# Routing one half step earlier in the second attention, and four buffers for the last tiles of the expert stage

**Profile.** How to read it: one execution, slowest core, us unless ns; L and a number is a source line. 1 busy time by engine, 2 the same in 40 slices (tenths; PEclk the granted TensorE clock), 3 DMA queues, 4 the chain that set the end, 5 groups by cost and what they waited for, 6 DMA issues and landing times. The chain is left out here.

```text
span 1707.6 us, 34743 instructions
## 1 busy us (share of the span) xinstructions
PE 1373.4 (80%) x11604; PEld 1094.9 (64%) x11605; DVE 1128.2 (66%) x2705; ACT 814.2 (48%) x1587; POOL 977.9 (57%) x922
## 2 busy tenths in 40 slices
PE   5978976778877799999999999960298887888790
PEld 3678963555654577776777776640288777877780
DVE  6665772898775546878788797872144455666674
ACT  3334532444543355656656565440166655555550
POOL 4577774656653111355555555677277776676772
PEclk9999987889999899999999999985599998999995
DMA  9987652599980000011111111286666688888865
GB/s 277 288 268 220 193 185 60 170 257 266 268 213 27 26 2 2 26 57 57 60 61 60 60 63 51 72 299 189 207 184 194 201 272 265 270 288 279 269 207 172
DMA packets 194101, 281.23 MB, mean 165 GB/s; under 512 B 28580, under 2 KB 160305, under 8 KB 191671
## 3 DMA queue, kind: packets, MB, share of 16 engines
q1 hardware_dynamic: 145446, 155.12, 32.8%
q0 software_dynamic: 34560, 84.30, 14.0%
q10 hardware_dynamic: 13968, 40.11, 7.3%
HBM read 137.66 MB, written 152.25 MB: 170 GB/s over the span
## 5 line engine op out<-in xcount | busy, mean ns | idle before, releaser
L2357 POOL DMA_INDIRECT y_rows<-se_ys,se_yidx x320 | 320.0, 1000 | 150.8 <-issue 108.0
L1522 POOL DMA_INDIRECT x_slots<-wide,a_sidx x256 | 257.3, 1005 | 72.6 <-issue 71.9
L1511 POOL TENSOR_TENSOR flat<-flat,a_rs 128x512 f32<-128x512 f32 x64 | 69.8, 1091 | 256.8 <-DVE a_rs L2004 256.8
L2379 PE MATMUL ps<-ident,se_xs 128*128 128x128 f32 x640 | 90.5, 288 | 132.3 <-DMA se_xs<-x_slots 115.9
L2379 PEld LDWEIGHTS ps<-ident,se_xs 128*128 128x128 f32 x640 | 75.8, 148 | 153.1 <-issue 143.5
L2390 PE MATMUL ps<-se_xsT,se_up 128*128 128x128 f32 x1280 | 167.3, 288 | 0.0
L2390 PEld LDWEIGHTS ps<-se_xsT,se_up 128*128 128x128 f32 x1280 | 160.9, 204 | 0.1
L2424 ACT COPY se_up<-w_up 128x256 f32 x320 | 105.9, 402 | 102.3 <-issue 101.8
L2491 DVE TENSOR_SCALAR se_ys<-ps,se_tail 128x256 f32<-128x256 f32 x160 | 70.0, 479 | 126.1 <-DMA y_rows<-se_ys,se_yidx 97.6
L2402 PE MATMUL ps<-wide,se_hT 128*128 x640 | 152.1, 381 | 0.1
L2402 PEld LDWEIGHTS ps<-wide,se_hT 128*128 128x128 f32 x640 | 116.4, 192 | 12.9 <-issue 0.5
(11 more groups left out here) (350 smaller groups left out, 3463.6 us busy)
## 6 DMA issues: line engine op xcount, KB each, us to landing
x_slots<-wide SPq DMA_DIRECT2D x50, 1032.0 KB, 14.4
se_xs<-x_slots SPq DMA_DIRECT2D x80, 516.0 KB
se_got<-y_rows ACTq DMA_DIRECT2D x64, 512.0 KB
wide<-x_slots SPq DMA_DIRECT2D x20, 516.0 KB, 5.5
e_xr<-in_x SPq DMA_DIRECT2D x16, 512.0 KB, 5.8
w_up<-in_up SPq DMA_DIRECT2D x8, 1024.0 KB, 17.9
wide<-in_down SPq DMA_DIRECT2D x5, 1024.0 KB, 10.9
y_rows<-se_ys,se_yidx POOLq DMA_INDIRECT x320
```

Source lines behind the costliest of these rows:

```text
L1511: pool.tensor_tensor(pn[:, m % 2].rearrange("p j h k -> p h j k"), sc[:, m % 2, :, :, 0:S], rs[:, m % 2].rearrange("p (h j) -> p h j", h=2 ...
L1522: pool.indirect_dma_start(out=x_slots, out_offset=bass.IndirectOffsetOnAxis(ap=sidx[:, r % 2, t, k_:k_ + 1], axis=0), in_=stage[:, t, k_, ...
L2357: pool.indirect_dma_start(out=y_rows, out_offset=bass.IndirectOffsetOnAxis(ap=yidx[:, (w - 2) % TR, b:b + 1], axis=0), in_=ys[:, w % 2, b, ...
L2379: last = pe.transpose(ps[:, b // 2, (b % 2 * C + c) * P:(b % 2 * C + c + 1) * P], xs[:, w % XR, b, c * P:(c + 1) * P], ident[:])
```

**Timings so far.**

| | us |
|---|---|
| median of three runs | 1705.99 |
| the profiled execution, its own time | 1709.44 |
| its span in the trace | 1707.6 |
| busy: PE, DVE, POOL, ACT | 1373.4, 1128.2, 977.9, 814.2 |
| second attention, half steps | 562 to 1101 |
| leftovers of routing and scatters | 1099 to 1208 |
| experts, first scatter to last | 1238 to 1679 |
| last four tiles summed and stored | 1680 to 1707.6 |

**Computes.**

```
# second attention: layernorm, 16 heads of 64, one shared key/value head, a null key, bias and causal mask
sim = q @ k.T + bias;  sim = where(causal_mask, neg, sim);  attn = softmax(sim)
out = layernorm(attn @ v @ Wo)                       # = z, the input of the routed experts

# routed experts: E = 64 in 8 groups, K = 8 chosen per token
scores = sigmoid(z @ router_w.T);  sfc = scores + correction_bias
group_scores = top2 of each group, summed;  the 4 best groups stay
tidx = top_k(masked sfc, 8);  tw = 2.5 * scores[tidx] / sum
out = sum over the 8 of tw * (relu(z @ up_w[e])**2 @ down_w[e]) + shared expert
x = x + out
```

**Change tried.** In the attention, the ages move. Scores, selection, positions and staging come one or two half steps earlier, and a block's 32 scatters are issued in six half steps (6, 6, 5, 5, 5, 5) from age 10 instead of in eight half steps of four from age 11.

In the experts' stage, PE does D before T and U in turns 0 to 3 (in effect 2 and 3, the first that have a D). And the last four tiles leave the half-tile pipeline: after its last turn (now 84) ACT waits for all scatters, then loads each tile whole (1 MB) into a buffer of its own, made from `xsT`, `up`, `xs` and `got`, and DVE sums it in four instructions.

```diff
-                def send(r, i):
-
-                    t = i // 2
-                    if i % 2 == 0:
-                        pool.wait_ge(w_staged, r * TPB + t + 1)
-                        pool.wait_ge(z_staged, r * TPB + t + 1)
-                    for k_ in range(K2 // 2 * (i % 2), K2 // 2 * (i % 2 + 1)):
+                SENT_UP_TO = (0, 6, 12, 17, 22, 27, TPB * K2)
+
+                def send(r, w):
+
+                    for n in range(SENT_UP_TO[w], SENT_UP_TO[w + 1]):
+                        t, k_ = n // K2, n % K2
+                        if k_ == 0:
+                            pool.wait_ge(w_staged, r * TPB + t + 1)
+                            pool.wait_ge(z_staged, r * TPB + t + 1)
                         pool.indirect_dma_start(
...
-                        if 11 <= age < 11 + HB:
-                            send(r, age - 11)
+                        if 10 <= age < 10 + len(SENT_UP_TO) - 1:
+                            send(r, age - 10)
...
-                    elif age in (7, 9, 11, 12):
-                        stage_z(r, (7, 9, 11, 12).index(age))
+                    elif age in (7, 8, 9, 10):
+                        stage_z(r, (7, 8, 9, 10).index(age))
...
                 def route_first(r, age, st):
                     if age == 2:
                         center_z(r, st)
-                    elif age == 6:
+                    elif age == 5:
                         choose_groups(r, st)
-                    elif age == 8:
-                        slots_of_blocks(r, st)
                     elif age == 12:
                         add_shared(r, 1)
 
                 def route(r, age, st):
                     if age == 3:
                         z_features_1(r)
+                    elif age == 4:
+                        scores_of(r, st)
                     elif age == 5:
-                        scores_of(r, st)
+                        choose(r, st)
                     elif age == 6:
-                        choose(r, st)
+                        weigh(r, st)
                     elif age == 7:
-                        weigh(r, st)
                         take_ranks(r)
-                    elif age == 9:
+                        slots_of_blocks(r, st)
+                    elif age == 8:
                         slots_of_rows(r, st)
                         slot_indices(r)
+                    elif age == 9:
+                        stage_weights(r, 0, st)
                     elif age == 10:
                         add_shared(r, 0)
-                        stage_weights(r, 0, st)
+                        stage_weights(r, 1, st)
                     elif age == 11:
-                        stage_weights(r, 1, st)
-                    elif age == 12:
                         stage_weights(r, 2, st)
                         stage_weights(r, 3, st)
...
+                LAST = BT // P
+                last_tiles = [buf.rearrange(f"{form} -> p ({form[2:]})")[:, 0:K2 * D].rearrange("p (k d) -> p k d", k=K2)
+                              for buf, form in ((xsT[:], "p w b c q"), (up[:], "p w b c m"), (xs[:], "p w b r"),
+                                                (got[:], "p h k d"))]
...
-                    plain(NG, HOLD + HALVES + 1)
+                    plain(NG, HOLD + HALVES - LAST * 2 + 1)
...
                     def turn(n, w, q, live, u):
+                        def rows_down():
+                            # the lines of D, which stood behind U
+                        ahead = isinstance(n, int) and n < TR
+                        if ahead:
+                            rows_down()
                         if live(0):
...
+                        if not ahead:
+                            rows_down()
...
-                    store(NT - 2, HALVES - 2)
-                    store(NT - 1, HALVES)
+                    for done in y_out[0] + y_out[1]:
+                        act.wait_ge(done, NG // 2 * 32)
+                    for i in range(LAST):
+                        if i >= 2:
+                            act.wait_ge(summed, HALVES - LAST * 2 + i - 3)
+                        act.dma_start(last_tiles[i], yv[NT - LAST + i].rearrange("p h k d -> p (h k) d")
+                                      ).then_inc(last_in[i][0], 16)
+                    for i in range(-2, LAST):
+                        store(NT - LAST + i, HALVES - LAST * 2 + i + 1 if i >= 0 else HALVES - LAST * 2 + 2 * i + 2)
...
+                    for i in range(LAST):
+                        landed, before = last_in[i]
+                        got_, tile, v = last_tiles[i], NT - LAST + i, HALVES - LAST * 2 + i
+                        dve.wait_ge(landed, before + 16)
+                        dve.tensor_tensor(got_[:, 0:4], got_[:, 0:4], got_[:, 4:8], ALU.add).then_inc(joined, 1)
+                        dve.wait_ge(joined, HALVES - LAST * 2 + 2 * i + 1)
+                        dve.tensor_tensor(got_[:, 0:2], got_[:, 0:2], got_[:, 2:4], ALU.add).then_inc(joined, 1)
+                        dve.wait_ge(joined, HALVES - LAST * 2 + 2 * i + 2)
+                        dve.wait_ge(added, v)
+                        dve.tensor_tensor(part[:], got_[:, 0], got_[:, 1], ALU.add).then_inc(summed, 1)
+                        dve.wait_ge(summed, v + 1)
+                        dve.tensor_tensor(acc[:, tile, :], part[:], acc[:, tile, :], ALU.add).then_inc(added, 1)
```

More of the change, by code:

```diff
@@ L2299, in slot_experts @@
                 block = ph.enter_context(nc.Block())
-                LAG = 2
+                LAST = BT // P
+                last_tiles = [buf.rearrange(f"{form} -> p ({form[2:]})")[:, 0:K2 * D].rearrange("p (k d) -> p k d", k=K2)
+                              for buf, form in ((xsT[:], "p w b c q"), (up[:], "p w b c m"), (xs[:], "p w b r"),
+                                                (got[:], "p h k d"))]
+                last_in = [(x_in[0], NG // XR * 16), (x_in[1], NG // XR * 16),
+                           (here[0], (NT - LAST) * 16), (here[1], (NT - LAST) * 16)]
                 def experts_of(eng, regs, g):
@@ L2372, in turn @@
                     def turn(n, w, q, live, u):
+                        def rows_down():
+                            if live(2):
+                                g = n - 2
+                                e = experts_of(pe, regs, g)
+                                pe.wait_ge(h_ready, g + 1)
+                                if isinstance(g, int) and g == 0:
+                                    pe.wait_ge(wd_in, (-(-EARLY // WCOLS) + FREED_BY_TILE + 1) * 16)
+                                for side, (free_, full) in enumerate(((y_act, ya_ps), (y_dve, yb_ps))):
+                                    wait(pe, free_, g - 1)
+                                    for b in range(2 * side, 2 * side + 2):
+                                        last = pe.matmul(y_bank(w, side)[:, (b % 2) * D:(b % 2 + 1) * D],
+                                                         hT[:, w % 2, b, :],
+                                                         w_dn[:, bass.ds(e[b], 1), :].rearrange("p o n -> p (o n)"),
+                                                         start=True, stop=True)
+                                    last.then_inc(full, 1)
+                        ahead = isinstance(n, int) and n < TR
+                        if ahead:
+                            rows_down()
                         if live(0):
@@ L2440, in turn @@
                             last.then_inc(y_act, 1)
-                        if u is not None and not (isinstance(u, int) and u >= HALVES):
+                        if u is not None and not (isinstance(u, int) and u >= HALVES - LAST * 2):
                             act.nop(nofuse=True)
```

**Forecast.** PE bounds the second attention, POOL the leftovers and the experts' stage until 1384 us, neither after. -2.5 - 9.2 + 2.4 - 6.5 = -15.8 takes the profiled 1709.44 to 1693.6; the median, 3.45 lower, is 1690.2 us, range 1682 to 1700.

**Effect.** The edit saved 1.1% of the run time.

The changed kernel took 1685.35 us (median of five runs, 1684.65 to 1695.35) against 1705.99 us: a ratio of 0.989, with a 95% interval of 0.986 to 0.992, or 18.8 us less (13.6 to 23.9). The forecast was 1690.2 us. The profiled execution is the longest of the five, 1695.35 us with a span of 1693.6; against the profile before, it is only 14 us shorter.

| us | before | after | difference |
|---|---|---|---|
| first to last normalisation of the second attention | 537.1 | 534.5 | -2.6 |
| leftovers, to the last scatter into `x_slots` | 108.6 | 98.8 | -9.8 |
| from there to SP's loads for the experts | 10.9 | 9.5 | -1.4 |
| to the first scatter into `y_rows` | 19.2 | 20.3 | +1.1 |
| first to 9th scatter into `y_rows` | 10.3 | 11.2 | +0.9 |

A forecast was written before the change was run, and what follows sets the result against it.

The forecast's parts named there:

- Attention, -2.5: Second attention: 0.25 us won per block, 1.5 in six blocks, and 1.0 in the last block; together -2.5 us.
- What I charged for the fifth half step: Attention, half step of `scores_of`: 0.2 us a block charged for blocks where `scores_of` does not fit in time.
- the margin of 0.23: Attention, fifth half step: next scores read by 942.25, PE wants them at 942.48, so `scores_of` fits by 0.23 us.
- the cover that I named for "nothing": Attention: POOL normalises up to 2.6 us later, costed at nothing because it runs a half step ahead of PE's use.
- Leftovers, -9.2: Behind the last normalisation: ten scatters fewer save 12.9 us, POOL waits 3.7 for block 6's staging; net -9.2 us.
- Rival B: Leftovers: staging takes POOL's place, tile 0 of block 6 comes no sooner, POOL waits 7.9 us: 1694.4; chance 0.1.
- First turns, +2.4: Experts' turns 2 and 3: D waits for U's square; 1.4 us before POOL's first scatter plus 1.0 left in turn 3.
- Rival D: Experts' first turns cost nothing and attention gives back all its waits: 1682.1 us; chance 0.08.
- The end, -6.5: Last four tiles: four 1 MB loads in flight replace eight rounds; 6.8 us sooner, taken as -6.5 for ACT's queue.
- "DVE alone" (-8.9): Bound for the last four tiles: -8.9 us where DVE's summing alone sets the end.
- Rival C: At the end, the four loads share the engines and land together at 1695.4: 1699.5 us in all; chance 0.09.
- Rival A: Attention's fifth half step: DVE late, PE waits and its clock can fall; 33.6 us in seven blocks: 1723.8; chance 0.07.

The follow-up runs named there:

- four_sends: The changed kernel with four scatters per half step over eight half steps from age 10; timed 14.0 us less than the kernel before.
- five_steps: The changed kernel with a block's scatters in five half steps (7, 7, 6, 6, 6) instead of six; timed 0.0 us against the kernel before.
- tail_only: The kernel before with only the last four tiles loaded whole in four loads; timed 5.8 us less than the kernel before.
- no_ahead2: The same kernel as no_ahead, run on another chip beside the changed kernel; timed 18.0 us less than the kernel before.
- no_ahead: The changed kernel without D ahead of T and U; timed 19.0 us less than the kernel before.

**Why the prediction was right, and where only its sum was.**

**Attention, -2.5.** Seven profiles with the new order and six-step scatters took 535.7 us on average (534.4 to 538.0), three with the old order 538.1 (537.1 to 539.5): -2.4. The sum is right by luck, as the errors of its terms cancel. By blocks, from PE's transposes: the five middle blocks took 72.55 us each before and 71.84 after, so each gives 0.7, not 0.25. The two waits of 0.41 and 0.45 for the shift are gone, and the new one is there, 0.55 for the forecast 0.4. What I charged for the fifth half step was not due: PE does not wait there in any middle block (the last row below); the margin of 0.23 held. And I had missed a third wait of the old order, for ACT's copy in `z_features_0` (line 1835, now 1837), which went from 1.14 to 0.69 us. The middle blocks of before and after:

```profile
926.93 1.99 PE L1632 MATMUL ps<-w_up 128*128 128x256 f32 x8 [1.14 <-ACT flat L1835]
```
```profile
906.79 0.40 PE L1557 MATMUL ps<-w_up 2*128 2x260 bf16 x2 [0.55 <-DVE flat L1994]
925.20 1.99 PE L1634 MATMUL ps<-w_up 128*128 128x256 f32 x8 [0.69 <-ACT flat L1837]
940.75 0.40 PE L1557 MATMUL ps<-w_up 2*128 2x260 bf16 x2
```

The last block has the other sign: forecast -1.0, measured +1.3 (57.3 us on average of three before, 58.6 of seven after, from its first transposes to the end of the last normalisation). Most of that is not PE's or DVE's path but POOL's queue: with six steps the last normalisation stands behind five scatters and starts 1.74 us after its sum is ready, before 0.09. In the kernel after:

```profile
1093.22 0.20 DVE L2006 RECIPROCAL a_rs<-a_rs 128x8 f32<-128x8 f32 x1
```
```profile
1095.16 1.06 POOL L1511 TENSOR_TENSOR flat<-flat,a_rs 128x512 f32<-128x512 f32 x1
```

Up to that sum the last block took 56.1 us before and 55.8 after: -0.3 for the forecast -1.0. The 1.7 us are scatters that the leftovers would else have held. In four_sends the normalisation starts 0.5 us after its sum.

Of the work that was to leave the path, some comes back onto it. The weights of block 5's tiles 2 and 3 now fall together into one half step that is shorter here than in a middle block (7.4 us for 9.15), and the shift behind them is late:

```profile
1071.78 0.69 DVE L2166 TENSOR_REDUCE wide<-flat 128x8 f32<-128x512 f32 x1
1072.50 0.70 DVE L1994 TENSOR_TENSOR flat<-ps,w_up 128x520 f32<-128x520 f32 x1
```
```profile
1073.26 0.40 PE L1557 MATMUL ps<-w_up 2*128 2x260 bf16 x2 [1.20 <-DVE flat L1994]
1076.45 3.20 PE L1664 MATMUL ps<-flat,wide 128*128 128x512 f32 x4
1088.67 0.66 PE L1574 MATMUL ps<-ident,flat 128*128 128x128 f32 x4 [1.67 <-POOL flat L1511]
```

After that wait TensorE runs partly at the lower clock (3.20 us for what takes 1.94; granted 0.86 over that half step). Then PE waits for POOL's normalisation, whose sum on DVE came behind the choice of the groups: the cover that I named for "nothing" is gone in this one block. four_sends has both waits as well (1.42 and 1.79 us), so they go with the new ages and not with the density. In the middle blocks the cover held: POOL normalises up to 2.1 us later, and at least 2.1 us are left before PE needs it.

**Leftovers, -9.2.** Right in size and mechanism. Mean of six profiles 99.3 us, of three with the old order 108.7: -9.3. 74 scatters, one wait before block 6 (3.15 us in three of the six, 4.53 in the others, 3.7 forecast), none before block 7. Its cause is DVE's staging, started before the last output tile as I had it. Rival B, a wait of 7.9, would have given 103.5 and is out. That staging can take POOL's place is what five_steps shows, where POOL waits 8.46.

**First turns, +2.4.** Mis-sized: +1.3. Both D wait bare for the square, as forecast. Of the 1.0 left over between the groups 0.9 is there (a gap of 1.24 us against 0.30). The 1.4 us before the first scatter are not: the means differ by 0.3, within a spread of 2.5. That start hangs on SP's loads, and one D more or less in front is small against them. Rival D, nothing at all, is wrong by the 0.9 (and its 1682.1 took off 2.9 where "nothing" is 2.4).

**The end, -6.5.** Mis-sized: -9.6 on average (29.3 us in three profiles, 19.7 in nine). In the pair of the earlier trace rows and the profile after, landing to end went from 27.8 to 19.05, 2.0 us less than the 21 that I named, and the 0.3 that I had added for ACT's queue was not needed either. The first load was issued 0.1 us after the last scatter's landing instead of 0.4 and took 4.9 us, 5 forecast; the next three additions came 3.0 us apart instead of 3.4; a tile took DVE 2.8 instead of 3.2, as the addition of 1024 numbers lasts 1.23 us and not twice 0.69. Landings and DVE are within 0.2 us a tile of each other, so neither "DVE alone" (-8.9) nor my -6.5 is quite it. Rival C is out: the second and third tile were there when DVE came to them, and the last was 0.47 us late. The Trainium skill ("DMA: Bandwidth & Descriptors", section on the anatomy of one DMA) would have put the last landing 11.6 us after the first issue; the trace has 13.9 (1674.65 to 1688.55) and doesn't bear it out. The section gives its figures for one DMA issued by GpSimd, and these are four issued by ACT.

**Sum.** -2.4 - 9.3 + 1.3 - 9.6, by the unrounded means -20.1, against the forecast -15.8. The difference is the end's 3.1 and the first turns' 1.1. Whether the times would have shown either sum is another matter: -15.8 lies inside all intervals of the kernel after, too.

**Rival A** did not happen in the change, by its own margin: 0.2 us in each middle block. five_steps took it away and lost 17.4 us in the attention, half of the price of 33.6 that I had set.

**What to carry to other kernels.**

Where one engine sets a stretch by a count of equal instructions, moving some of them under another engine's stretch pays at their full spacing, until the work that feeds the next ones becomes late; look for that point first (here between 74 and 70 left). Moving a producer earlier without moving the consumer that frees its buffer turns the buffer into a wait on the engine that fills it. And a part that only reorders (D ahead) should be timed by the stage it touches, since a stage elsewhere that swings by 10 us hides it in the time of the whole.

**What was not expected of the hardware.**

**The same wait, with and without a fall of the clock.** In block 1 PE waits 2.45 us at one place, in the old order and the new. In the kernel before, the matmuls that follow ran at full clock; in tail_only, whose attention is the same code, the first of them did not. The same holds of no_ahead2 and no_ahead, which are one kernel. The two kernels in this order:

```profile
630.45 0.38 PE L1555 MATMUL ps<-w_up 2*128 2x260 bf16 x2 [2.45 <-DVE flat L1992]
631.39 2.00 PE L1632 MATMUL ps<-w_up 128*128 128x256 f32 x8
633.22 3.62 PE L1592 MATMUL ps<-w_up,flat 128*128 128x256 f32 x16
```
```profile
631.68 0.38 PE L1555 MATMUL ps<-w_up 2*128 2x260 bf16 x2 [2.45 <-DVE flat L1992]
632.72 3.53 PE L1632 MATMUL ps<-w_up 128*128 128x256 f32 x8
```

It costs 1.7 us where it happens (the half step takes 11.56 us instead of 9.87), in eight of the thirteen profiles, of both orders. The granted clock of the kernel after was 0.50 from 632 to 634 us. The Trainium skill ("TensorE: Matmul & The Clock Gate", Part 1 on the clock gate) says that the chip's look at TensorE's activity is not tied to the kernel's start, so that one kernel can come out differently from run to run; these profiles agree.

**A small DVE operation beside POOL.** In the kernel after, an operation on 128x4 numbers took 1.63 us and ended as POOL's normalisation (1095.16 to 1096.22) was done; its like two rows before took 0.19. It started half a microsecond ahead of that normalisation; why it was held is not shown.

```profile
1094.20 0.19 DVE L2085 TENSOR_SCALAR a_stat<-a_stat 128x4 f32<-128x4 f32 x1
1094.63 1.63 DVE L2087 TENSOR_SCALAR a_stat<-a_stat 128x4 f32<-128x4 f32 x1
```

**The middle of the experts' stage** swings by 10 us (293.3 to 303.3) between executions, with the DMA engines at 0.82 of their time. What makes it swing was not tried and stays open.
